# Turning a group's sums on VectorE and ScalarE in place of TensorE

**Profile.** One profiled execution on the slowest core, in us unless ns is written; L12 is line 12 of the kernel. 1 busy time (PEld: TensorE's weight loads), 2 busy tenths in 40 slices (PEclk: granted clock), 3 DMA queues, 4 the chain that ended last, 5 costly groups with the idle time before them and its releaser, 6 DMA issues.

```text
span 727.1 us, 7909 instructions
## 1 busy us (share of the span) xinstructions
PE 710.6 (98%) x3136; PEld 585.9 (81%) x3136; DVE 632.2 (87%) x537; ACT 542.8 (75%) x437; POOL 0.2 (0%) x4
## 2 busy tenths in 40 slices
PE   4999999999999999999999999999999999999996
PEld 3888888888888888888888888888888888888884
DVE  3889889988899889889889798897979989798894
ACT  4777877776887787787887777786767878678782
POOL 0000000000000000000000000000000000000000
PEclk9999999999999999999999999999999999999999
DMA  8999999999999999999999999999999999999940
GB/s 294 417 421 420 418 417 420 420 417 421 422 423 419 422 405 395 376 396 392 380 393 393 373 377 420 364 397 381 379 423 345 417 383 381 420 340 421 365 181 14
DMA packets 42660, 277.40 MB, mean 381 GB/s; under 512 B 4736, under 2 KB 5632, under 8 KB 9984
## 3 DMA queue, kind: packets, MB, share of 16 engines
q1 hardware_dynamic: 42624, 276.91, 95.1%
HBM read 272.70 MB, written 4.19 MB: 381 GB/s over the span
## 4 chain that ended last, share of the span: by engine, by line
PE 97%; DMA 1%; ACT 0%; SPq 0%; DVE 0%; issue 0%; ACTq 0%; DVEq 0%
PE sums L362 32%; PE sums L364 32%; PE sums L368 32%; DMA raw<-adj_l 1%; PE turned L377 1%; ACT a_hi L193 0%; SPq L160 0%; SPq L159 0%; DVE stats L276 0%; DVE work L271 0%; ACT work L210 0%; ACT work L243 0%; PE turned L399 0%; ACTq L79 0%; ACT work L214 0%
## 5 line engine op out<-in xcount | busy, mean ns | idle before, releaser
L258 DVE TENSOR_TENSOR a_lo<-raw,a_hi 128x2048 fp32r<-128x2048 f32 x255 | 575.3, 2286 | 73.9 <-ACT a_hi L193 73.5
L193 ACT ACTIVATE a_hi<-raw 128x2048 fp32r<-128x2048 f32 x255 | 484.0, 1917 | 135.6 <-PE sums L368 103.3
L362 PE MATMUL sums<-a_hi,x_hi 128*128 128x512 f32 x1020 | 399.7, 392 | 2.1 <-ACT a_hi L193 2.1
L364 PE MATMUL sums<-a_hi,x_lo 128*128 128x512 f32 x1020 | 398.0, 390 | 0.0
L368 PE MATMUL sums<-a_lo,x_hi 128*128 128x512 f32 x1020 | 273.6, 390 | 0.0
L362 PEld LDWEIGHTS sums<-a_hi,x_hi 128*128 128x128 f32 x1020 | 192.2, 188 | 42.4 <-ACT a_hi L193 2.8
L368 PEld LDWEIGHTS sums<-a_lo,x_hi 128*128 128x128 f32 x1020 | 192.0, 188 | 40.1
L364 PEld LDWEIGHTS sums<-a_hi,x_lo 128*128 128x128 f32 x1020 | 192.3, 188 | 39.6
L199 ACT ACTIVATE work<-sums,consts_sb 128x512 f32<-128x512 f32 x15 | 10.2, 681 | 27.8 <-PE sums L368 27.8
L210 ACT ACTIVATE work<-work,moments 128x128 f32<-128x128 f32 x62 | 19.7, 391 | 0.8 <-DVE nrstd L295 0.8
L214 ACT ACTIVATE work<-work,nrstd 128x128 f32<-128x128 f32 x62 | 19.8, 392 | 0.0
(11 more groups left out here) (24 smaller groups left out, 38.5 us busy)
## 6 DMA issues: line engine op xcount, KB each, us to landing
raw<-adj_l SPq DMA_DIRECT2D x255, 1024.0 KB, 8.2
work<-x_l SPq DMA_DIRECT2D x15, 256.0 KB, 17.2
out_l<-work SPq DMA_DIRECT2D x15, 256.0 KB, 7.8
raw<-adj_l SPq DMA_DIRECT2D x4, 256.0 KB, 4.1
work<-x_l SPq DMA_DIRECT2D x4, 64.0 KB, 3.3
out_l<-work SPq DMA_DIRECT2D x2, 128.0 KB, 1.7
consts_sb<-consts_l SPq DMA_DIRECT2D x1, 64.5 KB, 19.7
```

The source lines that it names most:

```text
L193: act.activation(a_hi[:, t % SPLIT], raw[:, t % RAW], ACT.Copy).then_inc(hi_made, 1)
L258: vec.tensor_tensor(a_lo[:, t % SPLIT], raw[:, t % RAW], a_hi[:, t % SPLIT].bitcast(F32), ALU.subtract).then_inc(lo_made, 1)
L362: pe.matmul(sums[:, bank], x_hi[:, k * CHUNKS + c], a_hi[:, slot, c], start=(k == 0 and c == 0), stop=False)
L364: pe.matmul(sums[:, bank], x_lo[:, k * CHUNKS + c], a_hi[:, slot, c], start=False, stop=False)
```

**Starting point.**

- time, median of 3 runs: 727.8 us (727.27 to 727.93)
- the profiled execution's own time: 728.92 us
- its span: 727.1 us
- TensorE matmul busy: 710.6 us (98%)
- VectorE busy: 632.2 us (87%)
- ScalarE busy: 542.8 us (75%)
- DMA, mean over the span: 381 GB/s
- granted TensorE clock: 0.998

**Computes.**

```python
x, adj, W = ...                     # x 8192x128, adj 8192x8192, W 128, all fp32
y = adj @ (x * W) + x
out = (y - mean(y)) / sqrt(var(y) + 1e-5)     # over the 128 features of each row
```

**Change tried.** For all groups but the last, VectorE transposes each 32 x 32 square of the copied sums in place of TensorE (`turn`), into a new buffer `squares`. A square then lies in the right orientation but on the wrong partitions, and ScalarE copies 16 pieces of 32 partitions x 128 elements per group into `z` (`move_squares`), four behind each of four tiles. The host orders the rows of a group within `adj` so that each piece is contiguous in `squares`. The residual is added by one instruction over 512 columns, from SBUF, where there were two of 256 that read PSUM. The offsets of the steps grow (the statistics from 5 to 8 tiles, the normalizing from 12 to 15, the store from 22 to 25), and `APART` goes from 10 to 12. The last group is transposed by TensorE as before.

```diff
-TURN_AFTER = 1
 COPY_AFTER = 2
-RESIDUAL_AFTER = 2
-STATS_AFTER = 5
-VAR_AFTER = 7
-FACTOR_AFTER = 9
-NORM_AFTER = 12
-STORE_AFTER = 22
-APART = 10
+TURN_AFTER = 3
+MOVE_AFTER = 4
+ADD_AFTER = 8
+VAR_AFTER = 10
+FACTOR_AFTER = 12
+NORM_AFTER = 15
+STORE_AFTER = 25
+APART = 12
...
+        squares = sb("squares", [P, QUADS, BLOCKS, SQUARE])
...
+            def move_squares(g, i):
+                act.wait_ge(sums_turned, g + 1)
+                if g >= 1:
+                    act.wait_ge(rows_centred, g * BLOCKS)
+                for q in range(QUADS):
+                    act.activation(z[q * SQUARE:(q + 1) * SQUARE, :, i * SQUARE:(i + 1) * SQUARE],
+                                   squares[i * SQUARE:(i + 1) * SQUARE, q], ACT.Copy).then_inc(squares_moved, 1)
...
+                for i in range(QUADS):
+                    g = at(t, MOVE_AFTER + i)
+                    if g is not None:
+                        move_squares(g, i)
...
+            def turn(g):
+
+                vec.wait_ge(sums_copied, g + 1)
+                if g >= 1:
+                    vec.wait_ge(squares_moved, g * QUADS * QUADS)
+                vec.transpose(squares.rearrange("p q b f -> p (q b f)"), yT).then_inc(sums_turned, 1)
+
+            def add_rows(g):
+                vec.wait_ge(residual_made, g + 1)
+                vec.wait_ge(squares_moved, (g + 1) * QUADS * QUADS)
+                vec.tensor_tensor(z, z, xr, ALU.add).then_inc(z_made, 1)
...
-            def turn(g):
-                pe.wait_ge(sums_copied, g + 1)
-                if g >= 1:
-                    pe.wait_ge(z_made, 2 * g)
-                for b in range(BLOCKS):
-                    t = pe.transpose(turned[:, b // (BLOCKS // 2), b % (BLOCKS // 2)],
-                                     yT[:, b * P:(b + 1) * P], ident)
-                t.then_inc(sums_turned, 1)
...
             for t in range(1, TILES):
                 products(t)
-                g = at(t, TURN_AFTER)
-                if g is not None:
-                    turn(g)
...
+    tiles = tiles.copy()
+    rows = tiles[:-1].reshape(groups - 1, parts, P, CHUNKS, ROWS // P, QUADS, SQUARE)
+    tiles[:-1] = rows.swapaxes(-3, -2).reshape(groups - 1, parts, P, CHUNKS, ROWS)
```

More of the change, by code:

```diff
@@ L19 @@
 EPS = 1e-5
-TURN_AFTER = 1
+SQUARE = 32
+QUADS = P // SQUARE
 COPY_AFTER = 2
-RESIDUAL_AFTER = 2
-STATS_AFTER = 5
-VAR_AFTER = 7
-FACTOR_AFTER = 9
-NORM_AFTER = 12
-STORE_AFTER = 22
-APART = 10
+TURN_AFTER = 3
[6 more added lines that the diff above has]
+APART = 12
 def tile_order(groups, per_group):
@@ L125, in resnorm_program @@
         sums_turned = sem("sums_turned")
+        squares_moved = sem("squares_moved")
+        last_turned = sem("last_turned")
         residual_made = sem("residual_made")
@@ L259, in split_tile, with add_last @@
                                   ALU.subtract).then_inc(lo_made, 1)
+            def turn(g):
[7 more added lines that the diff above has]
+                vec.tensor_tensor(z, z, xr, ALU.add).then_inc(z_made, 1)
+            def add_last(half):
+                vec.wait_ge(last_turned, half + 1)
+                bs = slice(half * BLOCKS // 2, (half + 1) * BLOCKS // 2)
+                vec.tensor_tensor(z[:, bs], turned[:, half, 0:BLOCKS // 2], xr[:, bs], ALU.add).then_inc(z_made, 1)
             def residual(g):
                 if g >= 1:
-                    vec.wait_ge(z_made, 2 * g)
+                    vec.wait_ge(z_made, g)
                 cs = slice(g * BLOCKS, (g + 1) * BLOCKS)
@@ L267, in residual @@
                                   ALU.add).then_inc(residual_made, 1)
-            def add_rows(g, half):
-                bs = slice(half * BLOCKS // 2, (half + 1) * BLOCKS // 2)
-                vec.tensor_tensor(z[:, bs], turned[:, half, 0:BLOCKS // 2], xr[:, bs], ALU.add).then_inc(z_made, 1)
             def statistics(g, half):
-                vec.wait_ge(z_made, 2 * g + half + 1)
+                vec.wait_ge(z_made, g + 1 + (half if g == LAST else 0))
                 for b in range(half * BLOCKS // 2, (half + 1) * BLOCKS // 2):
@@ L309, in _ @@
                 split_tile(t)
-                g = at(t, RESIDUAL_AFTER)
+                g = at(t, TURN_AFTER)
                 if g is not None:
+                    turn(g)
                     residual(g)
-                g = at(t, STATS_AFTER)
+                g = at(t, ADD_AFTER)
                 if g is not None:
-                    vec.wait_ge(sums_turned, g + 1)
-                    if g >= 1:
[L317 to L320, removed]
+                    add_rows(g)
                     statistics(g, 0)
-                g = at(t, STATS_AFTER + 1)
+                g = at(t, ADD_AFTER + 1)
                 if g is not None:
@@ L330, in _ @@
                     factor(g)
+            vec.wait_ge(rows_centred, LAST * BLOCKS)
             residual(LAST)
-            vec.wait_ge(rows_centred, LAST * BLOCKS)
             vec.wait_ge(residual_made, LAST + 1)
[L335 to L338, removed]
+            add_last(0)
+            add_last(1)
             statistics(LAST, 0)
@@ L390, in _ @@
                 products(t)
-                g = at(t, TURN_AFTER)
-                if g is not None:
-                    turn(g)
-            pe.wait_ge(z_made, 2 * LAST)
             for half in range(2):
@@ L400, in _ @@
                                      yT[:, b * P:(b + 1) * P], ident)
-                t.then_inc(sums_turned, 1)
+                t.then_inc(last_turned, 1)
 def kernel(x, adj, L0_gnn_W):
```

**Estimate beforehand.** The prediction took TensorE to bound the kernel: 727.8 us, less 6.6 for the removed transposes, plus 0.5 for late low parts, gives 721.7 us, range 720.7 to 724.8.

**Effect.** The kernel now needs 1.8% more time.

The changed kernel takes 740.82 us (739.98 to 742.00, 4 runs), the kernel before 727.87 us beside it: a ratio of 1.0179, 95% interval 1.0163 to 1.0195. It is slower by 13 us where 6 us less was forecast.

What follows compares the result with a forecast made beforehand.

Steps and rivals of the forecast that it cites:

- its transposes are on that path: Between TensorE's tiles: four transposes per group take 0.44 us; fifteen of sixteen groups lose them, saving 6.6 us.
- The transpose on VectorE: On VectorE, one added transpose of 128x512 per group, estimated at 0.6 to 1.0 us.
- The moves: On ScalarE, sixteen per group: about 5 us, 3.1 us per tile for four tiles, falling back some 1.5 us.
- the first twelve groups: There the lead is full, so ScalarE falling back some 1.5 us costs nothing.
- The sum had 0.5 us: Allowance for VectorE's low parts coming late in the last three full groups: 0.5 us taken from 0 to 1.5.
- the last three full groups: Lead only two tiles; VectorE's low parts come up to 0.5 us late, 0 to 1.5 us in all.
- The other side, 731 us: Moves or transpose take twice the estimate, TensorE waits 0.7 us or more per group; slower by over 0.2%: chance 0.07.

**Why the prediction was wrong.**

The change made the kernel slower, 740.82 us against 727.87, because ScalarE has to wait for VectorE's transpose just ahead of its own slowest stretch. The transpose stood behind VectorE's split of one tile, and ScalarE, which runs in order, had only one tile more split when it came to the first move. It waited 1.2 us in four groups and 1.95 us in eleven, and went into four tiles that each cost it 3.28 us (a split of 1.92 and four moves of 1.31), where TensorE needs a tile every 2.72 us. The low parts then reached TensorE late, 1.49 us for every group of twelve tiles. With the transpose, and the rebuilding of `x` behind it, placed one tile earlier, and all the moves and the added work kept, the kernel took 720.99 us. With only the moves one tile later it took 720.12 us. With the transpose early and the wait put back by hand it took 738.08 us.

Point by point:

- *TensorE bounds the kernel before, and its transposes are on that path.* Right. With the transposes left out and nothing put in their place the kernel took 720.76 us, 7.1 us less; the forecast had 15 x 0.44 = 6.6 us. Per group it was 0.49 us: the copies of two groups' sums, sixteen tiles apart, lie 44.01 us apart with the transposes and 43.52 us without. The Trainium skill, in "VectorE: DVE Perf Modes", section "The three transpose paths", gives 390 ns for a 128x128 bf16 transpose on TensorE. The fp32 ones here read 272 ns each in the profile, and four of them cost 0.49 us, so the price in this stream of products, which decides here, is about 0.12 us each.
- *The transpose on VectorE costs 0.6 to 1.0 us.* Right: 0.70 us alone, 0.63 us until the next instruction starts. The same section says that VectorE transposes only blocks of 32x32, "not one 128×128 transpose"; this trace agrees, by the 240 moves that had to follow.
- *The moves cost about 5 us per group and 3.1 us per tile with its split.* Near: 4 x 1.31 = 5.2 us, and 3.28 us per tile. The forecast took the pace of four operations of 128x128, which last 391 ns each and follow every 0.29 us, so they overlap by 0.1 us. The moves last 309 ns and follow every 0.33 us, without overlap, and the splits between them did not overlap them either (1.92 us each here, 1.83 back to back). What ends the overlap, no run here tests. ScalarE so fell back 2.2 us over the four tiles and not 1.5. The Trainium skill, in "Perfetto Trace Analysis", section "Optimizing Scalar/DVE Operations", says that small operations carry a fixed access time and that larger ones help where the engine is saturated. The trace agrees: a rounding of 128x512 took 613 ns and one of 128x2048, four times the columns, 1911 ns, so by an estimate from these two some 180 ns of each do not grow with the columns. With half of the moves left out, so that a tile takes ScalarE 2.62 us, the kernel took 720.20 us, but the price of the moves alone lost nothing either: with all of them and the transpose one tile earlier it was 720.99 us.
- *In the first twelve groups the lead is full and the moves cost nothing.* This is the step that failed. It took ScalarE's lead over TensorE, which was full in the kernel before (ScalarE waited 103.3 us in all for TensorE to free a buffer, in the changed kernel 1.2 us), and held the moves against it alone. It did not ask what the first move waits for. That wait tied ScalarE to VectorE, once per group and at the start of the slow stretch. The sum had 0.5 us for everything that the added work would cost TensorE; measured against the kernel without any transposes (720.76 us) it was 20.1 us, and 16 us of it came from these very groups: from the copy of the second group's sums to that of the thirteenth the changed kernel took 386.3 us (211.96 to 598.21), the one with the early transpose 370.1 us (210.81 to 580.86).
- *In the last three full groups the lead is only two tiles, and the moves cost 0 to 0.5 us each.* Wrong for the same reason. The copies there are 44.53 us apart with the wait and 43.52 us without, 1.0 us per group. With the transpose one tile earlier the copies wait for TensorE as long (3.46 us) and the moves are as slow, and these groups lost nothing measurable.
- *The other side, 731 us, if a move or the transpose took twice the estimate.* That way did not happen; the durations were as estimated, and the loss came from an order of waits.

The changed schedule by itself, on the kernel before, took 728.05 us, so the later offsets are not part of the loss.

**What to carry to other kernels.**

When work moves to engines that run ahead of the bottleneck, sum not only their busy time but walk the new waits: for each, ask which instruction in the releasing engine's order must come first, and how far ahead the waiting engine then is. In the last three full groups a wait that cost nothing alone (1.22 us with half of the moves left out) and a slow stretch that cost nothing alone (3.28 us per tile with the transpose one tile earlier) lost 1.0 us per group when one stood right ahead of the other; in the groups twelve tiles apart the pair lost 1.5 us. The cure was one tile of distance between producer and consumer; where a period shows two engines idle in turn, look for it.

**What the runs showed of the hardware.**

The busy time of TensorE did not fall when it starved. It rose from 710.6 to 715.8 us though 60 transposes had gone; the same 3076 instructions without the stalls, with the transpose one tile earlier, read 702.0 us. The idle time that the profile gives for TensorE (span less busy) grew only from 16.5 to 23.6 us, 7 us of the 20 us that the stalls cost. The rest lies inside what counts as busy. A product reads 0.39 us but the next one starts 0.23 us behind it, so up to 0.16 us of a late start is covered by the record before. In these two lines of the changed kernel's timeline the second group of products should start at 201.55, 0.23 us behind the product before, and starts at 201.86, 0.31 us late; the profile shows 0.15 us of idle time:

```profile
201.32 0.39 PE L388 MATMUL sums<-a_hi,x_lo 128*128 128x512 f32 x1
201.86 1.21 PE L392 MATMUL sums<-a_lo,x_hi 128*128 128x512 f32 x4 [0.15 <-DVE a_lo L275]
```

The number of products from 184 to 593 us, 1729 in the changed kernel against 1806 with the transpose one tile earlier, and the distance between two copies of the sums, 34.13 against 32.64 us, showed the loss plainly.

The stalls did not cost any granted clock: from 184 to 593 us it was 1.00, the 2.4 GHz level, in the changed kernel as in the others.
